# Statistics one by one among attention's maxima, and expert weights read per tile from DRAM

## The chip, the cores and the metric

The kernel runs on one core of one Trainium2 chip. The metric is the device time of one execution in microseconds (us), the median of several runs. The core's engines are TensorE (PE, its weight loads PEld), VectorE (DVE), ScalarE (ACT), GpSimd (POOL) and SyncE (SP, which here only issues transfers).

## The reference

Two transformer-like layers over x of shape (4, 512, 128), each of two residual branches behind a layer norm:

```python
x = x + attention(layernorm(x))          # 16 heads of 8, causal, scores plus lambda * tanh(Q) J tanh(K)^T
x = x + moe_top1(layernorm(x))           # 8 experts, H=128, I=352: down(silu(gate x) * up x)
x = x + state_space(layernorm(x))        # 256 channels, 16 states, gated, convolution of 4, scan over time
x = x + moe_top2(layernorm(x))           # 8 experts, two of them per token, weights renormalised
```

In both mixtures of experts a router product gives eight logits per token; the largest one or two pick the experts. Every token's output depends only on its own row and its experts' three matrices (gate, up and down, 352 columns each, padded to 384).

## The kernel before

Tokens are 2048 rows, 16 tiles of 128. Four programs follow one another, each with one instruction stream per engine: `attention`, `region_ffn` for layer 0, `state_space`, `region_ffn` for layer 1.

**Attention** handles the 16 heads of four sequences in 16 groups of four heads. Step t computes on PE the scores of group t (ten units), the products for the row maxima of group t + 2 (eight units) and the value product of group t - 1. DVE reduces each maximum unit (L362) and PE may be at most two units ahead of it. ACT takes the exponentials. A function `host` puts routing work of the first FFN, for the 12 tiles of sequences 0 to 2, at fixed places (t, i) in this order on DVE, and (t, u) on PE; LAST is 17, and no maximum is left from t = 14 on. DVE's hosted work is: layer norm statistics of 8 tiles in one lump at (11, 7), their reciprocal roots by a Newton iteration (17 chained small operations) at (12, 7), normalisation at (13, 2); statistics, roots and normalisation of the last 4 tiles at (14, 2) and (14, 6); copies of the turned rows (L418); the choice of experts and the places of rows (`choose`, `place`). PE's hosted work is turns (L894), logits (L899) and ranks (L928, L930). With the positions known, POOL scatters tiles of rows into the DRAM table `sorted_x` by indirect transfers (L959), the first EARLY = 6 of them inside attention, the rest in the FFN's program.

**region_ffn** routes the remaining tiles (4 in layer 0, all 16 in layer 1, twice each for two experts), so that `sorted_x` holds the rows sorted by expert, each expert's region filled up with pad rows (L826, L835). NS tiles of 128 rows, 23 in layer 0 and 39 in layer 1, then go through the tile loop. At its start SP issues eight transfers that bring all experts' weights into SBUF, 4.6 MB (L838); both `w_all` and `w_now` lie in SBUF. After the routing SP waits for rows (L1043) and pads and weights (L1044), then issues one transfer for each tile (L1050) from a register address loaded at L1046, four tiles ahead by a ring of RING = 4. DVE loads the tile's expert into a register (L1125) and copies that expert's weights from `w_all` into the ring `w_now` (L1128). PE turns the tile (L1286), makes gate and up (L1297) and down (L1306) in a software pipeline: gate and up of tile s + 1, turn of tile s + 2, down of tile s. ACT makes xsT, silu and the copy of the result; POOL writes the result to DRAM (L1247). PE, DVE and ACT loop over four tiles at a time; SP and POOL have the loop written out.

## Time and profile before

| what | value |
|---|---|
| timed runs | 752.77, 756.14, 755.18 us, median 755.18 |
| profiled execution, its own time | 751.19 us |
| its span, from first to last instruction | 749.4 us |
| mean granted clock of TensorE | 0.902 |
| busy, share of the span | PE 76%, PEld 58%, DVE 68%, ACT 50%, POOL 47% |
| transfers | 59.96 MB, mean 80 GB/s |

Attention fills the span to about 255 us, the first FFN runs from there to 344, the state space to 583, the second FFN to the end. The time of the execution is its span and 1.8 us around it. Busy shares are means over four programs with different limits, so the stretches around the change are to be read by themselves: the steps of attention from 178 us on, the way from the last step into the first tile (255 to 282 us), and the two tile loops (282 to 334 and 644 to 731 us). A granted clock of 1.00 is 2.4 GHz, 0.50 is 1.2 GHz. "DMA share" is the mean busy share of the 16 DMA engines.

### The profile page before, as it was taken

Reading aid. Unit: us, or ns where it says so; the run is one execution under the profiler, and the core shown is the slowest. Engines: PE = TensorE matmul, PEld = TensorE weight load, DVE = VectorE, ACT = ScalarE, POOL = GpSimd, SP = SyncE. Lnnn points to the kernel's source line nnn. Section 1 sums busy time; section 2 is a strip of 40 time slices with the busy share of each in tenths; the row PEclk is TensorE's granted clock in tenths of the full one; section 3 lists DMA queues with packets and bytes.
Section 4 is the critical chain, followed back from the end, with each engine's and each line's share of the span. In section 5 each row is a group of like instructions: output and inputs, shape, how many; then the busy total and the mean of one; then the engine's idle time right before and its main releaser. Section 6 shows DMA issues by size and latency. Waiting matters only on the chain. (4 is left out here: it accounts for less than half of the span.)

```text
span 749.4 us, 13573 instructions
## 1 busy us (share of the span) xinstructions
PE 571.1 (76%) x4424; PEld 437.7 (58%) x4424; DVE 508.0 (68%) x1038; ACT 374.7 (50%) x766; POOL 348.9 (47%) x326
## 2 busy tenths in 40 slices
PE   2278999999889509974689989989979430699990
PEld 0145556556455309971377877777867320699990
DVE  7477777686786235645489889889898881365653
ACT  2124666665456304434677877786646210344442
POOL 6305032060000533552389778777783377255551
PEclk9998999999999758995999999999999655799995
DMA  3705014031000382211231320320330721122216
GB/s 89 188 21 166 5 49 125 3 124 49 2 2 3 121 251 56 64 39 56 83 103 43 109 90 29 115 85 30 128 99 1 278 77 61 48 65 58 64 43 178
DMA packets 52264, 59.96 MB, mean 80 GB/s; under 512 B 6032, under 2 KB 39632, under 8 KB 52208
## 3 DMA queue, kind: packets, MB, share of 16 engines
q1 hardware_dynamic: 46656, 50.15, 21.9%
q0 software_dynamic: 4160, 8.37, 3.4%
q10 hardware_dynamic: 1392, 0.74, 0.4%
q8 instruction: 29, 0.48, 0.3%
q14 instruction: 27, 0.22, 0.1%
HBM read 35.94 MB, written 10.51 MB: 62 GB/s over the span
## 5 line engine op out<-in xcount | busy, mean ns | idle before, releaser
L1565 POOL TENSOR_TENSOR m_inflow<-m_dx,m_b_all 128x1024 f32<-128x1024 f32 x64 | 152.2, 2401 | 55.9 <-DVE m_state L1528 22.7
L1528 DVE TENSOR_TENSOR_SCAN m_state<-m_decay,m_inflow 128x1024 f32<-128x1024 f32 x64 | 145.1, 2280 | 17.9 <-POOL m_inflow L1565 7.4
L1751 PEld LDWEIGHTS m_z<-pack_later_f,m_state 128*128 128x128 f32 x1024 | 125.4, 195 | 39.1 <-issue 25.2
L1751 PE MATMUL m_z<-pack_later_f,m_state 128*128 128x128 f32 x1024 | 128.3, 279 | 11.8 <-DVE x_sb L1517 6.5
L362 DVE TENSOR_REDUCE a_row_max<-a_mx 128x2 f32<-128x256 f32 (+3 forms) x128 | 102.2, 819 | 45.7 <-PE a_mx L679 45.4
L534 ACT ACTIVATE a_probs<-a_st 128x512 f32<-128x512 f32 x160 | 92.0, 596 | 77.2 <-PE a_st L651 75.4
L1682 ACT ACTIVATE m_decay<-m_rate,m_a_neg 128x511 f32<-128x511 f32 x128 | 83.5, 693 | 21.4 <-DVE m_state L1528 21.2
L677 PE MATMUL a_mx<-a_KA,a_QA 96*128 96x128 bf16 (+3 forms) x256 | 66.8, 314 | 22.9 <-DMA a_QA<-a_parts 13.6
L1135 DVE TENSOR_TENSOR f_hid<-f_sg,f_p_u 128x384 f32<-128x384 f32 x62 | 34.4, 554 | 57.2 <-PE f_p_u L1297 57.2
L649 PE MATMUL a_st<-a_QA,a_KA 99*128 99x512 bf16 (+3 forms) x256 | 66.3, 304 | 5.8 <-ACT a_probs L534 5.7
L1247 POOL DMA_INDIRECT f1r_pair_y<-f_y,f_pair x39 | 39.8, 1019 | 40.6 <-ACT f_y L1199 40.2
L1297 PE MATMUL f_p_g<-f_xsT,f_w_now 128*128 128x128 f32 x372 | 55.8, 288 | 0.2
L236 POOL TENSOR_TENSOR a_rest<-a_feat,a_parts 128x512 f32<-128x512 f32 x12 | 14.4, 1200 | 88.3 <-DVE a_parts L352 88.3
L1286 PE MATMUL f_p_turn<-pack_first_f,f_xs 128*128 128x128 f32 x62 | 17.7, 285 | 47.0 <-DMA f_xs<-f1r_sorted_x 30.9
L679 PE MATMUL a_mx<-pack_first_bf 128*128 128x128 bf16 x256 | 53.5, 228 | 0.0
L1297 PE MATMUL f_p_u<-f_xsT,f_w_now 128*128 128x128 f32 x372 | 53.1, 280 | 0.0
L1306 PE MATMUL f_p_y<-f_w_now,f_hid 128*128 128x128 f32 x372 | 51.8, 275 | 0.9 <-ACT f_y L1199 0.9
L677 PEld LDWEIGHTS a_mx<-a_KA,a_QA 96*128 96x128 bf16 x256 | 26.0, 102 | 43.2 <-DVE a_row_max L362 15.4
L959 POOL DMA_INDIRECT f0r_sorted_x<-a_feat,a_parts x12 | 11.8, 984 | 82.2 <-DVE a_parts L946 78.7
L1297 PEld LDWEIGHTS f_p_g<-f_xsT,f_w_now 128*128 128x128 f32 x372 | 48.8, 200 | 1.8 <-DVE f_hid L1135 1.3
L1297 PEld LDWEIGHTS f_p_u<-f_xsT,f_w_now 128*128 128x128 f32 x372 | 48.0, 197 | 0.0
L651 PE MATMUL a_st<-pack_first_bf 128*128 128x128 bf16 x256 | 47.9, 221 | 0.0
(252 smaller groups left out, 1045.4 us busy)
## 6 DMA issues: line engine op xcount, KB each, us to landing
m_b_all<-m_b_kept SPq DMA_DIRECT2D x64, 256.0 KB, 3.2
a_QA<-a_parts SPq DMA_DIRECT2D x44, 128.0 KB
a_KA<-a_parts SPq DMA_DIRECT2D x44, 128.0 KB
f0r_w_all<-in_f_w SPq DMA_DIRECT2D x8, 576.0 KB, 7.9
f1r_w_all<-in_f_w SPq DMA_DIRECT2D x8, 576.0 KB, 7.3
f_xs<-f1r_sorted_x SPq DMA_DIRECT2D x39, 66.0 KB, 1.9
f_back<-f1r_pair_y SPq DMA_DIRECT2D x8, 256.0 KB, 4.7
f_xs<-f0r_sorted_x SPq DMA_DIRECT2D x23, 66.0 KB, 1.9
```

The lines of the kernel that those rows point to most:

```text
L362: nc.vector.reduce_max(row_max[:, q % 2, r, 2 * p:2 * p + 2], mx[:, m % 2, :, 0:P * (r + 1)], AX_X).then_inc(mx_read, 1)
L534: nc.scalar.activation(dst, src, ACT.Exp).then_inc(exp_done, 1)
L649: mm(out, KA[0:ROWS + 3, b % 2, h, j * P:(j + 1) * P], QA[0:ROWS + 3, b % 2, h, j * P:S], start=True, stop=False)
L651: return mm(out[:, 0:P], ident_b[:], mask_k[:], start=False, stop=True)
L677: mm(mx[:, m % 2, a, 0:P * (r + 1)], QA[0:ROWS, b % 2, h, tiles[r]], KA[0:ROWS, b % 2, h, 0:P * (r + 1)], start=True, stop=False)
L679: last = mm(mx[:, m % 2, a, tiles[r]], ident_b[:], mask_q[:], start=False, stop=True)
L1297: last = mm(to[:, k, c:c + P], w_now[:, r, w0 + c:w0 + c + P], xsT[:, k, :], start=True, stop=True)
L1306: last = mm(p_y[:], hid[:, r % 2, c:c + P], w_now[:, r, 2 * IP + c:2 * IP + c + P], start=(c == 0), stop=(c == IP - P))
L1528: nc.vector.tensor_tensor_scan(state[:, i % 3, :, :].rearrange("p h t -> p (h t)"), decay[:, i % 2, :, :].rearrange("p h t -> p (h t)"), i ...
L1565: nc.gpsimd.tensor_tensor(inflow[:, k, :, :], dx[:, b % 2, :, :], b_all[:, k, :] .rearrange("p (o t) -> p o t", o=1) .broadcast_to([P, HAL ...
L1682: last = nc.scalar.activation(decay[:, i % 2, half, 1:], rate[:, b % 2, half, 1:], ACT.Exp, scale=a_neg[:, half, n:n + 1])
L1751: last = mm(z[:, i % 2, t * P:(t + 1) * P], state[:, i % 3, half, t * P:(t + 1) * P], w_out[:, half, :], start=(half == 0), stop=(half == ...
```

## The change

In attention the statistics of the 8 tiles are issued one at a time: one `bn_stats` before each of the eight maxima of t = 11, one `bn_aggr` before each of those of t = 12. One Newton iteration over all 12 tiles stands at (14, 2), one normalisation of all 12 at (14, 6); turns, logits, choice, ranks and places move later, the last of them to (16, 3). EARLY becomes 5.

In `region_ffn` the buffer `w_all`, its eight transfers and DVE's copies are gone. SP loads the tile's expert into a register and issues a transfer of that expert's 576 KB from DRAM into the ring `w_now`, once for each tile, ahead of the next tile's rows; it waits for the ring's slot (`y_psum`) and for the weights of two tiles before. PE waits for the transfer itself. Two semaphores, for even and odd tiles, count the landings. The first two tiles' weights are issued after the pads and before the wait for the rows.

```diff
@@ -25,7 +25,7 @@
...
 RING = 4
-EARLY = 6
+EARLY = 5
 ROW = D + 4
...
@@ -396,32 +396,33 @@
...
 
-                n = w.n // TT
-                if (t, i) == (LAST - 6, 7):
+                n, held = w.n // TT, w.n - TT
+                if t == LAST - 6:
                     dve.wait_ge(*misc_read(misc_turn("out", n - 2)))
                     dve.wait_ge(stacked, all_stacked)
-                    R.stats_of(dve, w, x_sb, link, 0, w.n - TT)
-                if (t, i) == (LAST - 5, 7):
-                    R.rstd_by_newton(dve, w, link, 0, w.n - TT)
-                if (t, i) == (LAST - 4, 2):
-                    dve.wait_ge(lo_ready, 4 * B)
-                    R.normalise(dve, w, x_sb, 0, w.n - TT)
+                    last = nc.vector.bn_stats(w.stats[:, i, :], x_sb[:, w.first + i, :])
+                    if i == held - 1:
+                        link(last)
+                if t == LAST - 5:
+                    nc.vector.bn_aggr(w.mv[:, i, :], w.stats[:, i, :]).then_inc(R.mv_ready, 1)
                 if (t, i) == (LAST - 3, 2):
                     dve.wait_ge(*misc_read(misc_turn("out", n - 1)))
-                    R.stats_of(dve, w, x_sb, link, w.n - TT, w.n)
-                    R.rstd_by_newton(dve, w, link, w.n - TT, w.n)
+                    R.stats_of(dve, w, x_sb, link, held, w.n)
+                    R.rstd_by_newton(dve, w, link, 0, w.n)
                 if (t, i) == (LAST - 3, 6):
-                    R.normalise(dve, w, x_sb, w.n - TT, w.n)
-                for k, at in enumerate(((LAST - 3, 4), (LAST - 3, 7), (LAST - 2, 0))):
+                    dve.wait_ge(lo_ready, 4 * B)
+                    for k in range(n):
+                        R.normalise(dve, w, x_sb, TT * k, TT * (k + 1))
+                for k, at in enumerate(((LAST - 2, 2), (LAST - 2, 3), (LAST - 2, 4))):
                     if (t, i) == at:
...
                                               ).then_inc(R.xnT_ready, 1)
-                if (t, i) == (LAST - 2, 3):
+                if (t, i) == (LAST - 2, 6):
                     dve.wait_ge(later_in, 32)
...
                     R.choose(dve, w, routed, link)
-                if (t, i) == (LAST - 2, 6):
+                if (t, i) == (LAST - 1, 3):
                     R.place(dve, w, ranked, link, False)
...
@@ -681,16 +682,16 @@
...
 
-                for n, at in enumerate(((LAST - 3, 4), (LAST - 3, 6), (LAST - 2, 0))):
+                for n, at in enumerate(((LAST - 2, 2), (LAST - 2, 4), (LAST - 2, 6))):
                     if (t, u) == at:
...
                         R.turn(pe, w, free_banks, TT * n, TT * (n + 1))
-                for n, at in enumerate(((LAST - 3, 8), (LAST - 2, 1), (LAST - 2, 3))):
+                for n, at in enumerate(((LAST - 2, 8), (LAST - 2, 9), (LAST - 1, 0))):
                     if (t, u) == at:
...
                         R.logits_of(pe, w, routed, TT * n, TT * (n + 1))
-                if (t, u) == (LAST - 2, 9):
+                if (t, u) == (LAST - 1, 3):
                     pe.wait_ge(R.logits_read, 1)
...
@@ -785,8 +786,7 @@
...
         sb = lambda name, shape, dt=F32: ctx.enter_context(self.nc.sbuf_tensor(f"{self.tag}r_{name}", shape, dt))
-        self.w_all, self.pad, self.pad_at = sb("w_all", [P, E, 3 * IP]), sb("pad", [P, self.SPARE, ROW]), \
-            sb("pad_at", [P, E], I32)
+        self.pad, self.pad_at = sb("pad", [P, self.SPARE, ROW]), sb("pad_at", [P, E], I32)
 
...
@@ -832,10 +832,7 @@
...
             row = eng.value_load(self.pad_at[0:1, e:e + 1], min_val=0, max_val=E * CAP - P)
-            eng.dma_start(self.sorted_x[bass.ds(row, P), :], self.pad[:, e, :]).then_inc(self.w_loaded, 16)
-
-    def weights(self, sp, A, e):
-        sp.dma_start(self.w_all[:, e, :], A[f"{self.tag}_w"][:, e, :]).then_inc(self.w_loaded, 16)
+            eng.dma_start(self.sorted_x[bass.ds(row, P), :], self.pad[:, e, :]).then_inc(self.padded, 16)
 
...
@@ -983,7 +980,7 @@
...
         KT, NS = R.KT, R.NS
-        w_all, steps, ident = R.w_all, R.steps, R.ident
+        steps, ident = R.steps, R.ident
         w_now = sb("w_now", [P, RING, 3 * IP])
...
@@ -1002,7 +999,8 @@
...
 
-        origin_ready, pair_ready, w_ready = sem("origin_ready"), sem("pair_ready"), sem("w_ready")
+        origin_ready, pair_ready = sem("origin_ready"), sem("pair_ready")
+        w_in = [sem("w_in0"), sem("w_in1")]
         if top_k == 2:
...
@@ -1035,19 +1033,31 @@
...
 
-            for e in range(E):
-                R.weights(sp, A, e)
             R.fill(sp, works)
             R.fill_up(sp, works, range(0, E, 2))
-            sp.wait_ge(origin_ready, 1)
+            def weights(s):
+                e = sp.value_load(expert[0:1, s:s + 1], min_val=0, max_val=E - 1)
+                if s >= RING:
+                    sp.wait_ge(y_psum, s - RING + 1)
+                if s >= 2:
+                    sp.wait_ge(w_in[s % 2], 16 * (s // 2))
+                sp.dma_start(w_now[:, s % RING, :], A[f"{tag}_w"][:, bass.ds(e, 1), :]).then_inc(w_in[s % 2], 16)
+
+            sp.wait_ge(origin_ready, 2)
+            weights(0)
+            weights(1)
             sp.wait_ge(R.rows_out, 16 * KT)
-            sp.wait_ge(R.w_loaded, 16 * (2 * E + 1))
+            sp.wait_ge(R.padded, 16 * (E + 1))
             for s in range(NS):
+                if s >= RING - 1 and s - RING + 3 < NS:
+                    weights(s - RING + 3)
                 row = sp.value_load(origin[0:1, s:s + 1], min_val=0, max_val=E * CAP + (NS - KT - 1) * P)
...
                 sp.dma_start(xs[:, s % RING, :], R.sorted_x[bass.ds(row, P), :]).then_inc(xs_in[s % RING], 16)
+            for s in range(NS - RING + 3, NS):
+                weights(s)
             for r in range(RING):
...
@@ -1107,7 +1117,7 @@
...
             link(nc.vector.tensor_scalar(expert_f[:], expert_f[:], float(E - 1), None, ALU.min))
-            link(nc.vector.tensor_copy(expert[:], expert_f[:]))
+            nc.vector.tensor_copy(expert[:], expert_f[:]).then_inc(origin_ready, 1)
             if top_k == 2:
...
@@ -1118,15 +1128,6 @@
...
 
-            dve.wait_ge(R.w_loaded, 16 * (2 * E + 1))
-
-            def weights(s, r):
-
-                e = dve.value_load(expert[0:1, bass.ds(s, 1)], min_val=0, max_val=E - 1)
-                if within(s, RING):
-                    dve.wait_ge(y_psum, s - RING + 1)
-                nc.vector.tensor_copy(w_now[:, r, :], w_all[:, bass.ds(e, 1), :]).then_inc(w_ready, 1)
-
             def hidden(s, k):
...
@@ -1136,13 +1137,9 @@
...
 
-                if within(s, 0, NS - 2):
-                    weights(s + 2, (r + 2) % RING)
                 if within(s, 0, NS - 1):
...
 
-            weights(0, 0)
-            weights(1, 1)
             hidden(0, 0)
...
@@ -1285,10 +1282,10 @@
...
 
-            def gate_up(s, r):
+            def gate_up(s, r, q):
 
                 k = r % 2
-                pe.wait_ge(w_ready, s + 1)
+                pe.wait_ge(w_in[k], 16 * (2 * q + r // 2 + 1))
                 pe.wait_ge(xsT_ready, s + 1)
...
@@ -1310,14 +1307,14 @@
...
                 if within(s, 0, NS - 1):
-                    gate_up(s + 1, (r + 1) % RING)
+                    gate_up(s + 1, (r + 1) % RING, q + (r + 1) // RING)
                 if within(s, 0, NS - 2):
...
             turn_in(1, 1, 0)
-            gate_up(0, 0)
+            gate_up(0, 0, 0)
             run_steps(pe, step)
```

## Rows read from the trace of the kernel before

**Rows 1.** Windows: us; PE, PEld, DVE, ACT, POOL busy; granted clock; DMA share; GB/s.

```profile
646.00:729.00 83.00, 82.81 (x717) 81.50 (x717) 49.19 (x75) 38.37 (x113) 43.75 (x72) 0.99 0.21 58
...
590.00:593.00 3.00, 3.00 (x15) 2.95 (x15) 1.30 (x10) 1.69 (x4) 0.00 (x0) 0.50 1.02 419
...
266.00:272.00 6.00, 0.00 (x0) 0.00 (x0) 3.41 (x15) 0.00 (x0) 4.20 (x5) 0.50 1.04 367
```

**Rows 2.** Timeline of PE, ends of the tile loops: start, us, engine, line, operation.

```profile
330.17 0.83 PE L1297 MATMUL f_p_g<-f_xsT,f_w_now 128*128 128x128 f32 x6
...
725.77 0.83 PE L1297 MATMUL f_p_g<-f_xsT,f_w_now 128*128 128x128 f32 x6
...
727.89 0.83 PE L1297 MATMUL f_p_g<-f_xsT,f_w_now 128*128 128x128 f32 x6
```

**Rows 3.** Timeline of PE, value products that open attention's last steps.

```profile
178.24 2.36 PE L622 MATMUL a_pv<-a_probs,a_V 128*32 128x512 f32 x32
...
189.03 2.36 PE L622 MATMUL a_pv<-a_probs,a_V 128*32 128x512 f32 x32
...
201.91 2.36 PE L622 MATMUL a_pv<-a_probs,a_V 128*32 128x512 f32 x32
...
215.59 0.28 PE L677 MATMUL a_mx<-a_KA,a_QA 96*128 96x256 bf16 x1 [3.24 <-DVE a_row_max L362]
...
216.03 2.36 PE L622 MATMUL a_pv<-a_probs,a_V 128*32 128x512 f32 x32
...
226.91 2.36 PE L622 MATMUL a_pv<-a_probs,a_V 128*32 128x512 f32 x32
...
237.23 2.36 PE L622 MATMUL a_pv<-a_probs,a_V 128*32 128x512 f32 x32
...
246.02 2.36 PE L622 MATMUL a_pv<-a_probs,a_V 128*32 128x512 f32 x32 [0.69 <-ACT a_probs L534]
```

**Rows 4.** Timeline of DVE in attention's end.

```profile
197.99 1.63 DVE L843 BATCH_NORM_STATS2 a_parts<-x_sb 128x6 f32<-128x128 f32 x8
...
210.87 0.16 DVE L868 TENSOR_SCALAR a_parts<-a_parts 128x8 f32<-128x8 f32 x1
...
245.84 0.17 DVE L946 CAST a_parts<-a_parts 128x12 uint32<-128x12 f32 x1
...
254.10 0.69 DVE L394 TENSOR_TENSOR x_sb<-a_misc,x_sb 128x512 f32<-128x512 f32 x1 [3.68 <-PE a_misc L642]
```

**Rows 5.** Timeline of POOL ahead of the tile loops.

```profile
255.98 0.11 POOL L808 MEMSET f_rows<- 128x16 f32 x1 [2.21 <-POOLq L133]
...
258.91 1.08 POOL L959 DMA_INDIRECT f0r_sorted_x<-a_feat,a_parts  x1 [0.44 <-POOL f0r_pad L820]
...
270.46 0.96 POOL L959 DMA_INDIRECT f0r_sorted_x<-f_rows,f_pos  x1 [0.30 <-issue]
...
637.67 0.95 POOL L959 DMA_INDIRECT f1r_sorted_x<-f_rows,f_pos  x1 [0.31 <-issue]
```

**Rows 6.** Waits of SP's queue: line, waited for, total us, times, longest.

```profile
SPq L1044 <- DMA f0r_sorted_x<-f0r_pad: 5.2, 1, 5.2
```

**Rows 7.** First tile's issue in each FFN, timeline of SP and line L1050.

```profile
278.33 0.37 SPq L1050 DMA_DIRECT2D f_xs<-f0r_sorted_x  x1
...
L1050 SPq DMA_DIRECT2D f_xs<-f1r_sorted_x x1: 365/365/365, 640.8 to 640.8; - x1
```

**Rows 8.** Line L834, pads' register loads, both FFNs: ns min/median/max, first and last start.

```profile
L834 SPq TENSOR_LOAD <-f0r_pad_at x4: 483/662/1041, 266.1 to 270.9; - x4
...
L834 SPq TENSOR_LOAD <-f1r_pad_at x4: 271/296/346, 613.8 to 617.2; - x4
```

**Rows 9.** Line L1046, the register loads of the first six tiles.

```profile
L1046 SPq TENSOR_LOAD <-f_origin x6: 268/272/275, 277.6 to 283.2; - x6
```

**Rows 10.** Line L838, first two weight transfers of the second FFN, issue and landing.

```profile
L838 SPq DMA_DIRECT2D f1r_w_all<-in_f_w x2: 338/382/426, 583.5 to 583.9; - x2
...
DMA to landing us min/median/max: 4.0/4.5/5.0
```

More of the change, by code:

```diff
@@ L777, in __init__ @@
         self.pair_y = nc.dram_tensor(f"{tag}r_pair_y", ((self.KT + self.SPARE) * P, D), F32, kind="Internal").ap()
-        self.consts_ready, self.w_loaded = sem("consts_ready"), sem("w_loaded")
+        self.consts_ready, self.padded = sem("consts_ready"), sem("padded")
         self.mv_ready, self.std_ready, self.xn_ready = sem("mv_ready"), sem("std_ready"), sem("xn_ready")
@@ L826, in fill @@
         sp.dma_start(self.sorted_x[E * CAP:, :].rearrange("(k p) d -> p k d", p=P),
-                     self.pad[:, E:, :]).then_inc(self.w_loaded, 16)
+                     self.pad[:, E:, :]).then_inc(self.padded, 16)
     def fill_up(self, eng, works, experts):
@@ L1061, in _ @@
                     sp.dma_start(out[b].rearrange("(n p) d -> p n d", p=P),
-                                 x_sb[:, b * TT:(b + 1) * TT, :]).then_inc(R.w_loaded, 16)
-                sp.wait_ge(R.w_loaded, 16 * (2 * E + 1 + B))
+                                 x_sb[:, b * TT:(b + 1) * TT, :]).then_inc(R.padded, 16)
+                sp.wait_ge(R.padded, 16 * (E + 1 + B))
         @block.vector
```

## The prediction

> **What bounds the kernel now.** I read the windows of the two tile loops first. In the second loop the matrix engine is busy 82.81 of 83.00 us at a granted clock of 0.99, beside a DMA share of 0.21 [rows 1]: the loop is bound by TensorE. The gate matmuls of two following tiles begin 2.12 us apart [rows 2]. VectorE's 0.76 us copy of a tile's weights lies beside that and costs nothing. So taking the copy away brings nothing by itself; what matters is whether the transfers that replace it keep a tile within 2.12 us.
>
> Then the timeline of attention's end, on the matrix engine. The value products (L622) open each step. A step without hosted work takes 189.03 - 178.24 = 10.79 us. The two steps with hosted statistics take 201.91 - 189.03 = 12.88 and 216.03 - 201.91 = 14.12 us, and in the second the engine waits 3.24 us for a maximum [rows 3]. The releaser there is VectorE, which runs 17 small chained operations from 210.87 on and, a step earlier, a lump of eight statistics, 1.63 us and their aggregations [rows 4].
>
> Then the way into the first tile loop. GpSimd scatters at a pitch of (270.46 - 258.91)/9 = 1.28 us, ten of them [rows 5]. SyncE then waits for the pads' landing, 5.2 us [rows 6], and issues the first tile at 278.33 [rows 7]. In this stretch the queues are jammed by 4.6 MB of weights: share 1.04 [rows 1]. In the second FFN the last scatter starts at 637.67 [rows 5] and the first tile is issued at 640.8 [rows 7]; weights landed long before.
>
> **Change, part one: attention.** All of it is on VectorE's queue, ahead of later maxima; PE and ACT wait behind those.
> (a) The eight statistics become one per maximum. The step of 12.88 returns to 10.79: 2.09. Each single one is about 0.2 us, and I leave 0.2 us in all for those that don't fall into a wait: -1.9.
> (b) The first Newton lump leaves; only eight aggregations remain, about 0.1 each. The step of 14.12 us also contains a head transposition, about 0.5, so 14.12 - 10.79 - 0.5 = 2.8; I take -2.7. The later Newton over twelve tiles costs what it cost over four, since these operations are of fixed length, and it stays where no maximum is left.
> (c) Normalisation of eight tiles moves out of the wait during the value products: -0.2.
> (d) PE's turns and logits (about 3.1 us) leave the step of 237.23 - 226.91 = 10.32 us, whose floor is then ACT, some 8.2, and mostly come back in the next (8.79 us, which has some 1.5 us of idle time to lend): -2.1 + 1.4 = -0.7 [rows 3].
> (e) The ranks and places now come after the last value product, ahead of VectorE's last outputs: +0.25.
> The last residual at 254.10 [rows 4] so comes 5.25 us earlier. But positions (245.84 now [rows 4]) are only written about 4 us after the last value product starts (246.02 - 5.5 + 3.8 = 244.3). Five scatters at 1.28 end at 250.7, after the residual (249.5). The block that began 1.2 us after the residual's end (254.79 to 255.98 [rows 4, 5]) now begins about 1.1 us after the scatters, at 251.8: shift -4.2, not -5.25.
> Bounds of part one: from 0 (all cover gone, and the late ranks cost as much as the lumps) to -5.5 us.
>
> **Part two: the way into the loops.** Seven early scatters instead of six go ahead of the last four. From the block's start GpSimd needs the same 2.9 us to its first scatter (258.91 [rows 5]), then ten pitches: last start 251.8 + 2.9 + 10 x 1.28 = 267.5, against 270.46. With no 4.6 MB ahead, I take the second FFN's distance from last scatter to first tile, 640.8 - 637.67 = 3.1 us [rows 5, 7], so the first tile is issued at 270.6 instead of 278.33: -7.7 including the 4.2 above. SyncE is free: its four pads end near 266.4 at the unjammed pitch (617.2 - 613.8)/3 = 1.13 us [rows 8], and weights(0) and (1) follow by 268.6. Their 1.2 MB are now under way while the last scatters land, so I give back 0.7: **-7.0 us**, with bounds -2 (landings as slow as before, and the late ranks unhidden) and -8.5. In the second FFN the scatters bound the entry before and after: 0.
>
> **Part three: the loops.** Per tile SyncE now loads two registers and issues two transfers. Order: weights(s-1), then tile s. Tile issues that wait for nothing have a pitch of (283.2 - 277.6)/5 = 1.12 us [rows 9]: 0.27 register load, 0.15 register arithmetic, 0.34 issue and gaps. The weights' half has the same instructions (its first issue 0.338 us [rows 10]). So the bare pitch is 2 x 1.12 = 2.24 us, already above TensorE's 2.12. SyncE, now idle four fifths of the loop, becomes the pace.
> To that comes what the register loads lose beside a busy DMA. At share 1.04 the four loads took 0.483, 0.662 (median), 1.041 us and the pitch was (270.9 - 266.1)/3 = 1.60; later, with light traffic, 0.271 to 0.346 and 1.13 [rows 1, 8]. In the loop, weights take about 1.43 us per tile at full share (576 KB at the 419 GB/s of [rows 1]), and the present 0.21 x 2.12 = 0.45 remains: 1.9 of 2.4, share 0.79, so bandwidth itself doesn't bind. I let each of two loads meet a burst with chance 0.6 and lose 0.14, the mean of the two nearest surcharges, 0.07 and 0.21: +0.17. Pitch T = **2.41 us**; bounds 2.24 and 3.20 (both halves at 1.60).
> Sum for a loop: from the first tile's issue to weights(2)'s are three tile issues, 3.36; then NS - 3 pitches; a landing of 4.0 [rows 10]; the last gate matmul. So 7.36 + 20T for the first and 7.36 + 36T for the second FFN, where it is now 330.17 - 278.33 = 51.8 and 727.89 - 640.8 = 87.1 [rows 2, 7]. Difference: 14.7 + 56T - 138.9 = 56T - 124.2. At 2.41: **+10.8 us** (at 2.24: +1.2, at 3.20: +55). What follows the last tile is unchanged.
> Other waits added ahead of SyncE's queue: a ring slot's release by y_psum, and the landing of the weights two tiles back. With a landing of 4.0 the latter asks 2T >= 4.2 and the former 3T >= 4.0 + 2.3; neither binds at 2.41. Tiles are queued behind both, but have a step to spare.
> The Trainium skill, page "DMA: Bandwidth & Descriptors", section "Anatomy of one DMA", fits a transfer as about 2.0 us plus its bytes at 436 GB/s; that would be 3.4 us here, 1.2 us less in the sum than with the trace's 4.0.
>
> **Sum.** -7.0 + 10.8 = +3.8 us on the profiled execution's own 751.19 (span 749.4 and 1.8 around it). The three timed runs have a median of 755.18, 4 us more, with nothing in the profile to place it; I carry the difference onto that: **759.0 us**.
>
> **Rivals.**
> Bare pitch (faster). If the transfers' bursts don't touch the register loads, T = 2.24 and the loops cost 1.2: -7.0 + 1.2 = -5.8, 749.4. For it: loads beside a moderate share of pads took 0.30 us at the median [rows 8]. Against: the window of share 1.04. It decides from T = 2.29 down (net below -3.8).
> Loads slowed as in the jam. Each load costs some 0.2 more on all tiles: T = 2.65, loops +24.2, net +17.2: 772.4. For it: every one of the four loads in the jam was at least 0.48 us. Against: it needs a backlog that a loop with one transfer every 2.6 us hardly has. The Trainium skill, the same page, section "Latency and other measured facts", puts the floor of such a load at about 600 ns; the trace's 0.27 is below it. By that floor, as an estimate, the pitch would be 2.9 and the time near 786.
> Landings bind. If one transfer's landing grows to the 5.0 us of the second one in a jam [rows 10], the two-back wait gives T = 2.6, and the loops 2 + 56 x 2.6 - 124.2 = +23.4: net +16.4, 771.6. For it: tiles' and results' transfers lie between. Against: share 0.79.
>
> **How the numbers follow.** Forecast (T 2.29 to 2.53) 0.45, bare pitch 0.25, slow loads 0.20, landings 0.10. A change under 0.5%, 3.8 us, can't be told from none. The forecast's own interval is 752 to 766, split about 0.02 faster, 0.25 same, 0.18 slower; with the rivals: faster 0.27, same 0.25, slower 0.48. The range runs from the bare pitch to the slow loads: 749 to 773. The point is from a sum of a gain and a loss of similar size, so the sign hangs on the pitch: 0.07 us of T is worth 3.9 us.
>
> **What would show it.** The profile of the changed kernel should have attention's two lumped steps at about 10.9 and 11.5 us; the first scatter after the last value product, the first tile of the first FFN at about 270 to 272 us. In the loops TensorE's waits ended by the weights' transfers, L1297 behind DMA, a pitch of 2.3 to 2.5 us, and SyncE never waiting for long. Wrong if TensorE's tiles keep 2.15 us (SyncE or the landings fit in), if SyncE mostly waits for w_in (landings bind), or if the first tile comes later than 274 us.

## The result and the profile after

The changed kernel takes 778.65 us (median of 4 runs, 776.08 to 782.91), the kernel before 755.21 (4 runs): ratio 1.033, 95% interval 1.028 to 1.0381. Forecast were 759.0 and a range of 749 to 773, so the prediction was wrong, on the slow side. The profiled execution took 778.21 us with a span of 776.3, against 751.19 and 749.4, at the same mean clock of 0.902: 26.9 us more between first and last instruction.

The windows of the two tile loops come first (us; PE, PEld, DVE, ACT, POOL busy; granted clock; DMA share; GB/s):

```profile
295.00:335.00 40.00, 34.52 (x284) 32.51 (x285) 8.12 (x15) 15.09 (x44) 17.44 (x30) 1.00 0.90 270
660.00:750.00 90.00, 78.66 (x656) 74.95 (x656) 18.84 (x34) 35.18 (x104) 39.59 (x68) 1.00 0.91 274
```

TensorE was busy 82.81 of 83.00 us in the second loop [rows 1]; now it is 78.66 of 90.00. The transfers' share went from 0.21 to 0.91, at only 274 GB/s. The page's chain of work that ended last, and its groups by cost, name the transfer:

```profile
DMA f_w_now<-in_f_w 9%; POOL f1r_sorted_x L956 3%; PE f_p_g L1294 1%; PE f_p_u L1294 1%; PE f_p_y L1303 1%; DMA f_back<-f1r_pair_y 1%; DMA f1r_sorted_x<-f_rows,f_pos 0%; DMA f1r_pair_y<-f_y,f_pair 0%; DVE x_sb L1152 0%; DVE x_sb L1158 0%; DMA f_xs<-f1r_sorted_x 0%; SPq L1054 0%; SPq L1044 0%; POOL f1r_pad L818 0%; POOL f_rows L812 0%
...
L1294 PE MATMUL f_p_g<-f_xsT,f_w_now 128*128 128x128 f32 x372 | 57.9, 294 | 19.0 <-DMA f_w_now<-in_f_w 18.3
```

The gate matmuls wait 18.3 us for weights. Who holds the weights up is in the waits of SyncE's queue (line, waited for, total us, times, longest):

```profile
SPq L1043 <- DMA f_w_now<-in_f_w: 12.0, 29, 0.9
SPq L1044 <- PE f_p_y L1303: 6.1, 14, 1.8
...
SPq L1054 <- DMA f0r_sorted_x<-f_rows,f_pos: 3.3, 1, 3.3
```

SyncE waits 29 times, 12.0 us in all, for the weights of two tiles before, and 14 times, 6.1 us, for the release of a ring slot. The prediction had excluded both. One stretch of the second loop shows it, SyncE's timeline first, then TensorE's:

```profile
700.12 0.34 SPq L1044 DMA_DIRECT2D f_w_now<-in_f_w  x1
...
702.76 0.34 SPq L1044 DMA_DIRECT2D f_w_now<-in_f_w  x1
...
705.57 0.34 SPq L1044 DMA_DIRECT2D f_w_now<-in_f_w  x1
```

```profile
700.14 0.93 PE L1294 MATMUL f_p_g<-f_xsT,f_w_now 128*128 128x128 f32 x6 [0.44 <-DMA f_w_now<-in_f_w]
702.79 0.91 PE L1294 MATMUL f_p_g<-f_xsT,f_w_now 128*128 128x128 f32 x6 [0.27 <-DMA f_w_now<-in_f_w]
705.59 0.91 PE L1294 MATMUL f_p_g<-f_xsT,f_w_now 128*128 128x128 f32 x6 [0.45 <-DMA f_w_now<-in_f_w]
```

The transfer issued at 700.12 lets the gate matmul start at 705.59 and, 0.02 us before that, SyncE issue the weights of two tiles on. So a landing takes 5.4 us here, counted up to the start of what waited for it, two are under way at a time, and a tile costs half of that: 2.7 us. From the fifth tile on, 31 gate products wait for weights; the time from the transfer's issue to their start has a median of 5.4 us in the first loop and 5.2 in the second.

Where the 26.9 us are follows from four instants of each trace. First tiles are issued at 277.89 and 651.32, the last gate products start here (timeline of PE):

```profile
340.27 0.84 PE L1294 MATMUL f_p_g<-f_xsT,f_w_now 128*128 128x128 f32 x6
...
754.10 0.83 PE L1294 MATMUL f_p_g<-f_xsT,f_w_now 128*128 128x128 f32 x6
```

| stretch | before | after | difference |
|---|---|---|---|
| start to the first tile, first FFN | 278.33 | 277.89 | -0.4 |
| first tile to last gate, first FFN | 51.8 | 62.4 | +10.5 |
| from there to the first tile, second FFN | 310.6 | 311.1 | +0.4 |
| first tile to last gate, second FFN | 87.1 | 102.8 | +15.7 |
| from there to the end | 21.5 | 22.2 | +0.7 |

The loops lost 26.2 us where 10.8 were forecast; the way into the first loop gained 0.4 where 7.0 were.

The way into the first loop is read in four timelines: attention's value products on PE, then DVE, POOL and SyncE.

```profile
179.14 2.36 PE L623 MATMUL a_pv<-a_probs,a_V 128*32 128x512 f32 x32
189.93 2.36 PE L623 MATMUL a_pv<-a_probs,a_V 128*32 128x512 f32 x32
201.13 2.36 PE L623 MATMUL a_pv<-a_probs,a_V 128*32 128x512 f32 x32
...
211.94 2.36 PE L623 MATMUL a_pv<-a_probs,a_V 128*32 128x512 f32 x32
...
222.82 2.36 PE L623 MATMUL a_pv<-a_probs,a_V 128*32 128x512 f32 x32
...
233.66 2.36 PE L623 MATMUL a_pv<-a_probs,a_V 128*32 128x512 f32 x32
...
243.02 2.36 PE L623 MATMUL a_pv<-a_probs,a_V 128*32 128x512 f32 x32
```

```profile
247.16 0.17 DVE L943 CAST a_parts<-a_parts 128x12 uint32<-128x12 f32 x1
...
251.56 0.69 DVE L394 TENSOR_TENSOR x_sb<-a_misc,x_sb 128x512 f32<-128x512 f32 x1 [3.68 <-PE a_misc L643]
```

```profile
247.63 1.13 POOL L956 DMA_INDIRECT f0r_sorted_x<-a_feat,a_parts  x1 [79.11 <-DVE a_parts L943]
...
252.88 0.96 POOL L956 DMA_INDIRECT f0r_sorted_x<-a_feat,a_parts  x1 [0.30 <-issue]
256.35 0.11 POOL L808 MEMSET f_rows<- 128x16 f32 x1 [2.52 <-POOLq L133]
...
272.02 0.96 POOL L956 DMA_INDIRECT f0r_sorted_x<-f_rows,f_pos  x1 [0.31 <-issue]
```

```profile
272.17 1.48 SPq L1044 DMA_DIRECT2D f_w_now<-in_f_w  x2
277.89 2.54 SPq L1058 DMA_DIRECT2D f_xs<-f0r_sorted_x  x3
```

This execution was 0.9 us late before any hosted work (179.14 against 178.24, [rows 3]). The two long steps shrank from 12.88 and 14.12 us to 11.20 and 10.81, the last two grew from 10.32 and 8.79 to 10.84 and 9.36: 3.9 us less in all. In the step of 10.84 us the granted clock was 0.84; where the same attention ran at 1.00 (e1, below) this step took 9.61 us. The last residual came at 251.56 instead of 254.10. But the positions were cast at 247.16, later than the 245.84 before [rows 4], the first instruction of the FFN's program came at 256.35 against 255.98 [rows 5], 3.5 us after the fifth scatter's start, and the first tile followed the last scatter by 5.9 us instead of 3.1.

### The profile page after: what moved, and what is told of

Read it like the earlier page. It is cut to its first block and busy times, and to the rows that moved or that the text cites. A ratio compares the mean times of both kernels' runs of the same rounds, so it can differ in the third digit from the quotient of the medians.

```text
span 776.3 us, 13674 instructions
## 1 busy us (share of the span) xinstructions
PE 579.6 (75%) x4424; PEld 440.9 (57%) x4424; DVE 458.4 (59%) x958; ACT 375.1 (48%) x766; POOL 345.8 (45%) x326
## 5 line engine op out<-in xcount | busy, mean ns | idle before, releaser
L1294 PE MATMUL f_p_g<-f_xsT,f_w_now 128*128 128x128 f32 x372 | 57.9, 294 | 19.0 <-DMA f_w_now<-in_f_w 18.3
L1190 ACT ACTIVATE f_sg<-f_p_g 128x384 f32<-128x384 f32 x62 | 30.5, 491 | 55.6 <-PE f_p_g L1294 53.9
L1244 POOL DMA_INDIRECT f1r_pair_y<-f_y,f_pair x39 | 38.1, 978 | 30.9 <-ACT f_y L1196 18.1
```

What stands on the lines that cost most here:

```text
L1294: last = mm(to[:, k, c:c + P], w_now[:, r, w0 + c:w0 + c + P], xsT[:, k, :], start=True, stop=True)
```

## The experiments

Each ratio is that of the timed runs to those of the kernel before on the same chip, with its 95% interval.

**The two parts apart.** Attention's part alone, the changed `host` lists on the kernel before with its `region_ffn`:

```diff
-EARLY = 6
+EARLY = 5
...
```

> The attention part alone, with five early scatters; the weights as in the kernel before. Theory of the prediction: attention's end and the way into the first loop gain 3 us or more, so about 751 to 752. Rival: the block's end hangs on GpSimd's last scatter and not on the residual, and the positions come no earlier than before (246.3 against 245.8 us once the runs' starts are laid together), while one scatter more goes behind the block's change: 0 to +2 us, 755 to 757.

Ratio 0.9976 (0.9952 to 1.0001): 751.33 us, at most a small gain. Its residual ends attention 4.0 us earlier (250.07), and still the FFN's program starts at 255.75 and the first tile is issued at 278.11. POOL's timeline, then SyncE's:

```profile
255.75 0.11 POOL L809 MEMSET f_rows<- 128x16 f32 x1 [2.51 <-POOLq L133]
...
271.49 0.95 POOL L960 DMA_INDIRECT f0r_sorted_x<-f_rows,f_pos  x1 [0.30 <-issue]
```

```profile
278.11 10.93 SPq L1051 DMA_DIRECT2D f_xs<-f0r_sorted_x  x8
```

The weights' part alone, the changed `region_ffn` behind the attention of before:

```diff
-EARLY = 5
+EARLY = 6
...
```

> The weights part alone, attention as before. The two loops of the changed kernel took 10.5 and 15.7 us longer from the first tile's issue to the last gate matmul (62.4 against 51.8, 102.8 against 87.1). If the two parts add up and attention gives nothing, the whole loss is here: +24 to +26 us, near 780. If attention's part did gain its 3 to 5 us, this one is at 782 or above.

Ratio 1.0317 (1.025 to 1.0384), 776.19 us. A loop's pitch is here and below the mean distance of following gate products from the fifth tile on, first loop and second: 2.66 and 2.61 us, where the changed kernel has 2.72 and 2.65 and the kernel before 2.16 and 2.19. The loss is all in the weights' part.

**What sets the loop's pitch.** A third of the bytes, with the same instructions:

```diff
-sp.dma_start(w_now[:, s % RING, :], A[f"{tag}_w"][:, bass.ds(e, 1), :])...
+n = 3 * IP if s < RING else IP
+sp.dma_start(w_now[:, s % RING, 0:n], A[f"{tag}_w"][:, bass.ds(e, 1), 0:n])...
```

> Both changes, but from the fifth tile on a transfer brings only a third of the expert's bytes (192 of 576 KB); the rest of the slot keeps an earlier tile's weights. SyncE's instructions and waits are the same. Theory of the landings (a transfer takes 5.2 us to land, two may be in flight, so a tile costs 2.65): the landing falls to about 3 us, the tile to SyncE's bare pitch of 2.24 or so, 56 tiles x 0.4 = 22 us less: about 757. Rival of the register loads or of SyncE's instructions: the pitch doesn't care for bytes, and the time stays within 4 us of 778.

Ratio 1.0045 (1.0015 to 1.0074). In the second loop (timeline of SP) the weights and tiles are issued alternately, 1.14 us apart, with no wait:

```profile
704.75 0.34 SPq L1045 DMA_DIRECT2D f_w_now<-in_f_w  x1
705.89 0.34 SPq L1059 DMA_DIRECT2D f_xs<-f1r_sorted_x  x1
707.02 0.34 SPq L1045 DMA_DIRECT2D f_w_now<-in_f_w  x1
```

So SyncE's own pitch is 2.27 to 2.28 us, and the whole price of SyncE as the pace is about half a per cent, 0.7% if attention's small gain (e1) is set aside. The other 2.8% hang on the bytes.

No wait for the weights of two tiles before, one semaphore for each ring slot instead:

```diff
-        w_in = [sem("w_in0"), sem("w_in1")]
+        w_in = [sem(f"w_in{r}") for r in range(RING)]
...
-                if s >= 2:
-                    sp.wait_ge(w_in[s % 2], 16 * (s // 2))
...
```

> Both changes, with one landing semaphore for each of the four ring slots, so that the wait for the weights two tiles back is gone and only the slot's release holds an issue back (about three in flight at most). Theory of the landings: the tile is then bound by slot reuse, 3T = 5.2 + 2.3, T = 2.5, or less: 56 x 0.15 = 8 us less, about 770. Rival of the bandwidth (the loops' DMA share is 0.91, and 0.7 MB a tile is all that they move): more in flight only queue up, the time stays at 776 to 780. Rival of SyncE's instructions: also unchanged, or better by less than 2 us.

Ratio 1.0226 (1.0189 to 1.0263), 770.35 us, pitches 2.53 and 2.57. A part comes back; the wait that takes the place of the old one is the ring slot's release, in SyncE's waits, 14.9 us in all:

```profile
SPq L1042 <- PE f_p_y L1301: 14.9, 24, 1.2
```

Eight slots, weights issued up to four transfers deep and several tiles ahead:

```diff
+W_RING = 8
...
+                if s >= W_RING:
+                    sp.wait_ge(y_psum, s - W_RING + 1)
                 if s >= RING:
-                    sp.wait_ge(y_psum, s - RING + 1)
-                if s >= 2:
-                    sp.wait_ge(w_in[s % 2], 16 * (s // 2))
...
+                    sp.wait_ge(w_in[s % RING], 16 * (s // RING))
+                sp.dma_start(w_now[:, s % W_RING, :], ...).then_inc(w_in[s % RING], 16)
...
-                if s >= RING - 1 and s - RING + 3 < NS:
-                    weights(s - RING + 3)
+                if 2 <= s + 1 < NS:
+                    weights(s + 1)
...
```

> Both changes, with eight ring slots for the weights and four transfers allowed in flight, each issued several tiles ahead. Theory of the landings: a landing of 5 us is then covered, and the tile falls to SyncE's own pitch, 2.28 us in the run with a third of the bytes: about 757, 21 us under the changed kernel. Rival of the bandwidth: the DMA engines were busy 0.91 x 2.65 = 2.4 us for each tile; if that is the work itself, a tile can't go below 2.4 and the time stays at 764 or above.

Ratio 1.0111 (1.007 to 1.0151), 760.47 us, pitches 2.27 and 2.26, and SyncE waits for no weights at all. Full bytes now cost a tile what a third of them did. With the deeper queue the first gate product starts 5.7 us after its tile's issue in both FFNs (275.27 to 280.98 in the first) instead of e3's 3.2. The median is 3 us above e3's, but the two traced executions have spans of 756.1 and 756.8, so they don't show where these 3 us lie. Its windows, and the issues of the second loop (timeline of SP):

```profile
660.00:730.00 70.00, 67.00 (x587) 65.67 (x586) 16.87 (x31) 31.55 (x93) 35.45 (x62) 1.00 0.98 313
```

```profile
701.09 0.34 SPq L1045 DMA_DIRECT2D f_w_now<-in_f_w  x1
702.23 0.34 SPq L1059 DMA_DIRECT2D f_xs<-f1r_sorted_x  x1
703.37 0.34 SPq L1045 DMA_DIRECT2D f_w_now<-in_f_w  x1
```

The issues are again 1.14 us apart, but the share is 0.98. Whether SyncE or the bandwidth binds was open, and two kernels with fixed weight addresses settled it. First the changed kernel:

```diff
-                e = sp.value_load(expert[0:1, s:s + 1], min_val=0, max_val=E - 1)
...
-                sp.dma_start(w_now[:, s % RING, :], A[f"{tag}_w"][:, bass.ds(e, 1), :]).then_inc(w_in[s % 2], 16)
+                sp.dma_start(w_now[:, s % RING, :], A[f"{tag}_w"][:, s % E, :]).then_inc(w_in[s % 2], 16)
```

> Both changes, but the address of a tile's weights is fixed beforehand (expert s mod 8, so the values are other ones), without SyncE's register load, about 0.57 us less of its instructions for each tile. Two in flight as in the changed kernel. Theory of the landings: nothing binds there, 774 to 780. Rival of SyncE's instructions: up to 56 x 0.4 = 22 us less.

Ratio 1.0266 (1.0226 to 1.0306), 772.31 us, 1.7 below the theory's 774 to 780; pitches 2.57 and 2.56. SyncE has fewer instructions and waits in their place, for landings 35.5 us instead of 12.0 and for slots 19.3 instead of 6.1. So with two transfers under way its instructions cost a tile 0.15 us at most, and less beside e2's 2.66 and 2.61; the waits still bind. Then the eight slots with the same edit:

```diff
-                e = sp.value_load(expert[0:1, s:s + 1], min_val=0, max_val=E - 1)
...
+                sp.dma_start(w_now[:, s % W_RING, :], A[f"{tag}_w"][:, s % E, :]).then_inc(w_in[s % RING], 16)
```

> The kernel with eight weight slots and up to four transfers in flight, now with fixed addresses (tile s takes expert s modulo 8, so the results are not the reference's) and no register load for the weights. It tells what binds the eight-slot kernel at 2.27 us per tile. Theory (SyncE's instructions bind it, two transfers and two register loads): without one load, 0.27 us and its arithmetic, SyncE's own pitch falls under 2.0, the loops fall back to TensorE's 2.13 to 2.18 us and the time is 753 to 756. Rival (the bandwidth of the queues, share 0.97, binds it): the pitch stays at 2.25 to 2.30, the time at 759 to 761, and SyncE shows waits for landings in place of its work.

Ratio 1.0027 (0.9998 to 1.0057), 756.82 us. Its windows, and TensorE's timeline:

```profile
660.00:730.00 70.00, 70.00 (x629) 70.00 (x628) 18.30 (x33) 33.78 (x99) 38.63 (x66) 1.00 0.94 321
```

```profile
703.95 0.83 PE L1293 MATMUL f_p_g<-f_xsT,f_w_now 128*128 128x128 f32 x6
706.07 0.86 PE L1293 MATMUL f_p_g<-f_xsT,f_w_now 128*128 128x128 f32 x6
```

TensorE is busy for all of the window, tiles follow each other by 2.12 us, and 321 GB/s are moved. So the bandwidth suffices for a tile's 576 KB every 2.12 us; 2.27 was SyncE's register load and its arithmetic. The time is 0.8 us above the first theory's range: the profiled execution issues its first tile only at 281.24. There the weights of tiles 0 and 1, without a register load, are issued at 273.16, 0.6 us before the last scatter starts, and the tile follows that scatter by 7.5 us; the experiments on the entry, below, bear on this.

**The copy that was removed.** The kernel before without VectorE's copies, TensorE reading `w_all`:

```diff
-                if within(s, 0, NS - 2):
-                    weights(s + 2, (r + 2) % RING)
...
-                pe.wait_ge(w_ready, s + 1)
...
-                        last = mm(to[:, k, c:c + P], w_now[:, r, w0 + c:w0 + c + P], xsT[:, k, :],
+                        last = mm(to[:, k, c:c + P], w_all[:, r, w0 + c:w0 + c + P], xsT[:, k, :],
```

> The kernel before without VectorE's copies: the matrix engine reads the weights of experts 0 to 3 straight from the full set in SBUF (values are other ones for most tiles). If the copies were covered, as the prediction held, the loops keep their 2.16 to 2.19 us a tile: within 2 us of the kernel before. If they cost in the loop of the second FFN (its longest tile is 2.31 against 2.15), up to 2 us less.

Ratio 1.0003 (0.9977 to 1.003). The pitch falls from 2.16 and 2.19 to 2.13, some 3 us over both loops by the traces, which the timed runs don't show. The traced execution doesn't either, as its attention was late by itself (last value product at 250.81, before 246.02). So the copy was covered all but for 0.03 to 0.06 us a tile.

**The way into the first loop.** The changed kernel, with weights 0 and 1 issued after the waits for rows and pads:

```diff
             sp.wait_ge(origin_ready, 2)
-            weights(0)
-            weights(1)
             sp.wait_ge(R.rows_out, 16 * KT)
             sp.wait_ge(R.padded, 16 * (E + 1))
+            weights(0)
+            weights(1)
```

> The changed kernel with the first two tiles' weights issued after SyncE's waits for the rows and the pads instead of before them. In the changed kernel the first tile of the first FFN is issued 5.9 us after GpSimd's last scatter has started, in the second FFN 3.1. Theory (the two weight transfers of 1.2 MB fill the queues in which the last scatters' rows land): first tile issue about 3.5 us after the last scatter, so about 2.3 us earlier than that distance now, but the first gate product then waits for a landing behind it, some 3 to 4 us, so the time is 779 to 781, no better than the changed kernel's 778.7. Rival (the scatters land slowly in this FFN for another reason): the distance stays at 5.5 to 6 us and the time is 780 to 783.

Ratio 1.0388 (1.0334 to 1.0441), 782.12 us. POOL's timeline, then SyncE's:

```profile
270.86 0.96 POOL L956 DMA_INDIRECT f0r_sorted_x<-f_rows,f_pos  x1 [0.30 <-issue]
```

```profile
273.91 1.48 SPq L1044 DMA_DIRECT2D f_w_now<-in_f_w  x2
276.16 2.54 SPq L1058 DMA_DIRECT2D f_xs<-f0r_sorted_x  x3
```

The expectation gave the first tile's distance from the last scatter as 3.5 us and forgot the two weight issues that now stand between; the distance is 5.3. Read at SyncE's first action behind the wait, the theory holds: weights(0) is issued 3.05 us after the last scatter's start, where in the changed kernel the wait held until shortly before 277.89, 5.9 us after it. The two transfers ahead cost the rows' landing 5.9 - 3.05, some 2.8 us. The weights' part alone (e2) bears this out: there they were issued at 274.19, 1.4 us after the last scatter's start, and the first tile followed that start by 3.7 us. Put behind the wait they save nothing: the first gate product then starts 10.6 us after the last scatter, against 9.1, and the 782.12 us are above the theory's 779 to 781 and inside the rival's 780 to 783. So the landing decides between the two, not the time.

The 4.6 MB of the kernel before hold up the same landings. Seven of the eight transfers were moved into attention, into the stacks of the third sequence, which are dead by then:

```diff
+            sp.wait_ge(mx_psum, MX_UNITS * NG * (B - 1))
+            sp.wait_ge(st_psum, ST_UNITS * NG * (B - 1))
+            for e in range(E - 1):
+                R.weights(sp, A, e)
...
+            qk = sb("a_qk", [P, 2, 2, H, S], BF16)
+            R.w_all = qk[:].rearrange("p a c h s -> p (a c h s)").bitcast(F32)[:, 0:E * 3 * IP]...
```

> The kernel before, with seven of the eight weight transfers of the first FFN issued inside attention, from the end of group 11's scores on, into the stacks QA and KA of the third sequence, which nothing reads any more; the eighth follows at the FFN's start. It tests what the jam of 4.6 MB at the FFN's entry costs. In the kernel before the first tile is issued 7.9 us after the last scatter; in the second FFN, where the weights land long before, 3.1. Theory (the jam holds up the landings of pads and rows): the distance falls to about 3.1 us, the first tile comes near 273.6 and the time falls by 4 to 5 us, ratio 0.994. Rival (the transfers in attention disturb its own transfers, or the distance has another cause): the distance stays above 6 us, ratio 0.999 to 1.003.

Ratio 0.9921 (0.9892 to 0.995), 747.10 us. POOL's timeline, then SyncE's:

```profile
272.18 0.96 POOL L965 DMA_INDIRECT f0r_sorted_x<-f_rows,f_pos  x1 [0.30 <-issue]
```

```profile
275.52 5.97 SPq L1056 DMA_DIRECT2D f_xs<-f0r_sorted_x  x6
```

The distance from last scatter to first tile is 3.3 us instead of 7.9. The jam was worth 4.5 us, and this is the gain that the prediction expected of the removal of `w_all`. The first tile came at 275.52 and not near 273.6, as the last scatter itself was 1.7 us later than before (272.18 and 270.46); the granted clock was 0.82 in the step from 199.42 to 215.54 us, which took 16.12 us instead of 14.12.

**The good half of attention's edit.** The kernel before with single statistics in step 11, the Newton iteration's 17 operations spread over steps 12 and 13, most of them one at a time, and the normalisations one per maximum after that, but turns, logits, ranks and places where they were, and EARLY 6:

```diff
+                if t == LAST - 6:
+                    last = nc.vector.bn_stats(w.stats[:, i, :], x_sb[:, w.first + i, :])
...
+                for _ in range(ops):
+                    next(roots[0])
+                if t == LAST - 4 and i > 2 or (t, i) == (LAST - 3, 0):
...
+                    for k in ((i - 3,) if i else (5, 6, 7)):
+                        R.normalise(dve, w, x_sb, k, k + 1)
```

> The kernel before with its weights and its later hosted places, but the eight statistics one by one, the Newton steps spread over the maxima and the waits of two attention steps, and the normalisation one tile at a time. The positions should come 3 to 4 us earlier, and all that follows with them: 748 to 752 against 755. If the lateness of single operations adds up in front of the value products, the gain is under 2 us.

Ratio 0.996 (0.9937 to 0.9983), 749.64 us. In the profiled execution the two steps take 11.20 and 11.15 us (value products at 189.14, 200.34 and 211.49), but its last steps were stretched: the granted clock fell from 1.00 to 0.65 there. Its windows:

```profile
200.00:222.00 22.00, 20.82 (x215) 12.98 (x215) 19.10 (x61) 12.78 (x24) 0.00 (x0) 1.00 0.01 3
...
236.00:248.00 12.00, 10.66 (x85) 6.00 (x77) 3.28 (x14) 5.23 (x10) 0.00 (x0) 0.65 0.00 0
```

So this trace can't show where the gain arrives; the timed runs show that it does.

**Both together.** The last two edits in one kernel:

```diff
+            for e in range(E - 1):
+                R.weights(sp, A, e)
...
+                for _ in range(ops):
+                    next(roots[0])
```

> The same early weights together with e8's single statistics and single steps of the Newton iteration, and the kernel before's later places for turns, logits, ranks and EARLY 6. Theory (the two gains lie one after the other, 0.4% and 0.6%): ratio 0.988 to 0.992, a kernel faster than both. Rival (they cover each other, as the scatters of GpSimd set the entry in both): ratio no better than the lower of the two alone, 0.994 to 0.996.

Ratio 0.9868 (0.9839 to 0.9898), 743.84 us: faster than both kernels. The product of the two, 0.9921 x 0.996 = 0.988, lies in the interval, so the gains add up and the rival, that they cover each other, is out. POOL's timeline, then SyncE's:

```profile
243.17 1.13 POOL L989 DMA_INDIRECT f0r_sorted_x<-a_feat,a_parts  x1 [75.87 <-DVE a_parts L976]
...
267.23 0.96 POOL L989 DMA_INDIRECT f0r_sorted_x<-f_rows,f_pos  x1 [0.31 <-issue]
```

```profile
270.88 10.84 SPq L1080 DMA_DIRECT2D f_xs<-f0r_sorted_x  x8
```

The last scatter starts at 267.23 instead of 270.46 in the kernel before, 3.2 us earlier, and the first tile follows it by 3.65 us instead of 7.87, 4.2 us less. So the first tile is issued at 270.88 instead of 278.33: 7.45 us, against 7.2 in the span (742.2 and 749.4). The gain reaches the end whole. The early weights have a price of their own: the step from 199.90 to 212.14 us, beside them at a DMA share of 0.81, took 12.24 us where e8's took 11.15, and TensorE waited 1.3 us in it for a small transfer of attention (`a_neg_max`).

## Why the prediction was wrong, point by point

**What bounds the kernel.** Held in the main. TensorE bound the loops, and the copy was free but for 0.03 to 0.06 us a tile (e7).

**The landing: the step that failed and that decides.** "With a landing of 4.0 ... neither binds at 2.41." The 4.0 us was the first of eight transfers, with none of them ahead of it [rows 10]. In the loop two transfers are under way most of the time, beside tiles and results, and what waited for a landing went on 5.2 to 5.4 us after its issue, so the two-back wait gave T = 2.6 to 2.7. The ring slot's release had been excluded with the same 4.0: 3T of at least the landing plus 2.3 gives 2.5 to 2.6 with 5.2 to 5.4. It held SyncE for 6.1 us in the changed kernel, and it is the floor that e4 met at 2.53 and 2.57. The formula for the loops was sound: with the measured pitches 20 x 2.72 + 36 x 2.65 - 124.2 = +25.6, measured +26.2. This is the rival "landings bind", mechanism and size (T = 2.6, +23.4), which was given 1 in 10; its 5.0 us had been read from the second transfer of a jam, and that this lies near the loop's 5.2 to 5.4 is in part luck. It was set aside because the forecast share was 0.79; but a share below 1 says nothing of how long one transfer takes when only two may be under way. e4 and e5 took the wait away by depth, e3 by bytes, and e6 showed that SyncE's instructions cost at most 0.15 us a tile beneath it.

The rule of the Trainium skill, page "DMA: Bandwidth & Descriptors", section "Anatomy of one DMA — SWDGE (gpsimd) path", 2.0 us plus bytes at 436 GB/s, which the page fits on transfers issued by GpSimd, gave an estimate of 3.4 us. The traces of these transfers, issued by SyncE, have 4.0 for the first of eight and 5.2 to 5.4 for one that shares its engines. The measurement decides.

**SyncE's pitch.** The bare 2.24 held: 2.27 to 2.28 in e3. The surcharge of 0.17 on two register loads beside busy queues was wrong. At share 0.90 the 62 loads of the expert took 0.263 to 0.418 us with a median of 0.273 (line L1039 of the changed kernel):

```profile
L1039 SPq TENSOR_LOAD <-f_expert x62: 263/273/418, 271.5 to 748.3; - x62
```

So the high share is not what made the loads of the pads take 0.48 to 1.04 us [rows 8]; what did was not isolated. The rival "loads slowed as in the jam" reached nearly the right time, 772.4, by a mechanism that isn't there. The Trainium skill, the same page, section "Latency and other measured facts", puts the floor of such a load near 600 ns; this trace's loads are at less than half of that.

**The first tile: -7.0 forecast, -0.4 measured.** The differences, in the order of time:

- The start of this stretch was 0.9 us late in this execution, which isn't the change's.
- The steps gave 3.9 instead of 5.5. (a) and (b) held: -1.7 and -3.3 for -1.9 and -2.7. (d) was too high: in e1, the same attention at full clock, the last two steps take 9.61 + 9.37 = 18.98 us against 19.11 before, so the moved turns and logits gave 0.1 us where 0.7 were forecast. In the changed kernel's own execution they cost 1.1 us, and 1.2 of that difference is the clock, which fell to 0.84 in the first of the two steps.
- The positions, and what follows them: they were ready 4.1 us after the last value product began instead of 3.8 (before: 0.2 ahead of it). Five scatters and the change of programs then took 9.2 us, not 7.5: the FFN's first instruction comes 3.5 us after the fifth scatter's start, not 2.4, and the first scatter starts 0.5 us after the positions. So the FFN began at 256.35 instead of 251.8. The prediction saw that the scatters would set the start, but it read the change of programs off the residual's end, 1.2 us. In the kernel before, too, the scatters set it: the sixth starts at 252.82, 3.2 us ahead of the FFN's first instruction at 255.98 [rows 5], and this distance stays at 3.1 to 3.2 us in the six traces with six early scatters, while the residual's end lies 1.2 to 2.1 us ahead. e1 shows the same by itself: residual 4.0 us earlier, program 0.2.
- The last scatter to the first tile took 5.9 us; forecast were 3.1 and 0.7 given back. weights(0) and (1) are issued 0.15 us after the last scatter's start, ahead of its landing (e9).

Together 0.9 (start) + 1.6 (steps) + 0.3 and 1.7 (positions, scatters and change of programs) + 2.1 (landing) = 6.6 us. The windows of the step with the slow clock, the changed kernel's and then e1's, and the sixth early scatter of the kernel before (POOL's timeline):

```profile
222.82:233.66 10.84, 9.29 (x79) 5.00 (x77) 8.26 (x44) 7.11 (x14) 0.00 (x0) 0.84 0.01 3
```

```profile
223.71:233.32 9.61, 7.86 (x78) 4.09 (x77) 7.71 (x42) 7.01 (x14) 0.00 (x0) 1.00 0.01 3
```

```profile
252.82 0.96 POOL L959 DMA_INDIRECT f0r_sorted_x<-a_feat,a_parts  x1 [0.30 <-issue]
```

**The sum.** The forecast missed by 778.65 - 759.0 = 19.7 us: 15.4 in the loops, 6.6 at the entry and 1.1 elsewhere, less 3.5, since the changed kernel's median lies 0.4 above its profiled execution (778.65 - 778.21) where the 4.0 of before had been carried on (755.18 - 751.19). Two slips in the working change nothing: at T = 2.29 the net is -3.0 us and not -3.8, and 576 KB at 419 GB/s take 1.41 us and not 1.43.

## What to carry to other kernels

When a transfer for each tile replaces a preload, the pitch is the landing divided by how many may be under way, down to the next floor, which was here the slots (e4) and then the issuing engine's own instructions (e5). Take the landing from transfers in company, and count the semaphores and slots that limit the depth before counting bandwidth. When early work is hurried, follow it to the last gate: here statistics, residual and scatters all had to move together, and it was the bulk load jammed ahead of small landings, not its copy, that was worth removing, by starting it where the queues were nearly idle, at a price of some 1.1 us in attention (e12).

## What the runs showed of the hardware that was not expected

- The same 576 KB land after 4.0 us at the head of a jam and 5.2 to 5.4 with two under way, at 274 GB/s and a share of 0.91. With more under way the share is hardly higher, 0.94 to 0.98, and moves 313 to 321 GB/s. The busy share of the DMA engines isn't what they move.
- Register loads on SyncE keep a median of 0.27 us beside a share of 0.9, 0.42 at most.
- A program on GpSimd whose last work is indirect scatters is followed by the next one's first instruction 3.1 to 3.7 us after the last scatter's start, in all fourteen traces (249.67 to 252.81 in e12, 252.88 to 256.35 in the changed kernel): 3.1 to 3.2 after six early scatters, 3.5 to 3.7 after five.
- The granted clock can fall at attention's end in one execution and not in the next of the same work: the step of 10.84 us at 0.84 in the changed kernel took 9.61 us at 1.00 in e1, the attention being the same. In e8, with other work there, it was 0.81 and then 0.65 for some 25 us.
